# A graph and linear attention layer on one core: another order of the key features, the edge product and what consumes them

**Trace summary.** The page is one execution under the profiler, slowest core; times in us unless marked ns, Lnnn a source line. Parts: engine busy times, 40 slices in busy tenths (PEclk is TensorE's granted clock), DMA queues, the critical chain, the costliest instruction groups (busy, mean ns, idle before and its releaser), DMA issues.

```text
span 3795.1 us, 80138 instructions
## 1 busy us (share of the span) xinstructions
PE 3434.4 (90%) x20662; PEld 1749.1 (46%) x20662; DVE 2429.1 (64%) x5411; ACT 1208.5 (32%) x2194; POOL 2177.2 (57%) x2217
## 2 busy tenths in 40 slices
PE   6459999999999999889999999999999999999899
PEld 2225554544555545444444444434443444434455
DVE  5555555555555555457777777777777777775776
ACT  0334333334333333222222212222222212222776
POOL 1105777777777777756666666666665666651000
PEclk9679999999999999899999999999999999999999
DMA  2111111111111111147676776767776776763453
GB/s 87 61 56 47 60 57 57 48 58 47 47 47 58 58 47 47 35 128 223 207 221 202 227 227 204 221 210 227 213 222 195 228 230 205 217 211 128 154 192 144
DMA packets 243623, 526.89 MB, mean 139 GB/s; under 512 B 78388, under 2 KB 78516, under 8 KB 238968
## 3 DMA queue, kind: packets, MB, share of 16 engines
q0 software_dynamic: 124928, 303.70, 27.7%
q1 hardware_dynamic: 91704, 155.89, 11.6%
q10 hardware_dynamic: 26688, 63.97, 4.8%
HBM read 418.74 MB, written 104.66 MB: 138 GB/s over the span
## 4 chain that ended last, share of the span: by engine, by line
PE 53%; DVE 15%; issue 15%; DMA 6%; SPq 4%; ACT 4%; DVEq 2%; POOL 1%; ACTq 0%; POOLq 0%
PE ps L1457 19%; PE ps L1558 7%; PE ps L1646 5%; PE ps L1736 3%; PE ps L1869 3%; PE ps L1655 3%; DMA agg_d<-arena 2%; PE ps L1792 2%; DMA arena<-in_x 2%; DVE nmax L1262 2%; PE ps L1534 2%; PE ps L1474 1%; DMA arena<-h_d,slots 1%; DVE arena L1179 1%; DVE slots L1064 1%
## 5 line engine op out<-in xcount | busy, mean ns | idle before, releaser
L638 POOL DMA_INDIRECT arena<-h_d,slots x1152 | 1133.1, 984 | 639.5 <-issue 322.3
L630 POOL DMA_INDIRECT slots_d<-edge x1024 | 1003.0, 980 | 466.3 <-issue 337.3
L1190 DVE SCALAR_TENSOR_TENSOR arena<-arena,keep,ps 128x512 f32<-128x512 f32 x576 | 427.8, 743 | 237.3 <-PE ps L1646 114.4
L1646 PE MATMUL ps<-arena 128*64 128x512 f16 x3456 | 467.4, 386 | 49.4 <-DVE arena L1179 40.6
L1457 PE MATMUL ps<-arena 128*128 128x512 f16 x1536 | 357.8, 387 | 30.4 <-ACT arena L723 28.9
L1457 PE MATMUL ps<-arena,w_s 128*128 128x512 f16 x1536 | 354.8, 382 | 23.8 <-DVE arena L1342 22.4
L1179 DVE SCALAR_TENSOR_TENSOR arena<-lane_ids,slots 128x128 f16<-128x128 f32 x1156 | 352.7, 346 | 0.2 <-DVE slots L1358 0.2
L1655 PE MATMUL ps<-w_s,arena 128*128 128x512 f16 x1536 | 349.4, 380 | 2.0 <-DVE arena L1342 1.2
L1646 PEld LDWEIGHTS ps<-arena 128*64 128x64 f16 x3456 | 155.1, 109 | 277.4 <-DVE arena L1179 100.0
L753 ACT ACTIVATE arena<-ps 128x512 f32<-128x512 f32 x256 | 138.6, 595 | 439.3 <-PE ps L1727 439.3
L1558 PE MATMUL ps<-arena 128*128 128x65 f32 x2048 | 259.9, 289 | 11.7 <-DVE kv L1084 11.7
(11 more groups left out here) (235 smaller groups left out, 4516.0 us busy)
## 6 DMA issues: line engine op xcount, KB each, us to landing
arena<-h_d,slots POOLq DMA_INDIRECT x1152
agg_d<-arena SPq DMA_DIRECT2D x129, 128.0 KB
arena<-in_x SPq DMA_DIRECT2D x16, 1024.0 KB
xn_d<-arena SPq DMA_DIRECT2D x16, 1024.0 KB, 4.3
qT_d<-arena SPq DMA_DIRECT2D x16, 1024.0 KB, 3.9
h_d<-arena SPq DMA_DIRECT2D x16, 1024.0 KB
slots_d<-edge POOLq DMA_INDIRECT x1024
arena<-in_x ACTq DMA_DIRECT2D x16, 1024.0 KB, 11.2
```

The source lines that it names most:

```text
L630: pool.indirect_dma_start(out=slots_d, out_offset=bass.IndirectOffsetOnAxis(ap=addr[:, c:c + 1], axis=0), in_=rec[:, c, :], in_offset=None ...
L638: pool.indirect_dma_start(out=ring[:, gr % GS, t, :], out_offset=None, in_=h_d, in_offset=bass.IndirectOffsetOnAxis(ap=slots[:, gr * GT + ...
L1190: vec.scalar_tensor_tensor(acc[:, k % AR, :], acc[:, (k - 1) % AR, :], keep[:, bass.ds(s, 1)], ps[:, SEG0 + k % 2, :], ALU.mult, ALU.add). ...
L1646: ins = mm(ps[u * LANES:(u + 1) * LANES, SEG0 + k % 2, :], oh[:, k % 2 * SUP + u, p, :], ring[:, gr % GS, k % GSUP * SUP + u, q * D:(q + 1 ...
```

**Starting point.**

| what | before |
|---|---|
| median time, us | 3798.75 |
| profiled execution, time and span, us | 3796.83 and 3795.1 |
| TensorE busy in the span, us and share | 3434.4, 90% |
| VectorE | 2429.1, 64% |
| ScalarE | 1208.5, 32% |
| GpSimd | 2177.2, 57% |
| stage 413 to 1562 us (phase A): TensorE, VectorE, ScalarE, GpSimd busy, us | 1061.03, 618.88, 436.73, 850.82 of 1149.00 |
| stage 1562 to 1700 us (start of phase B): the same | 106.00, 63.18, 37.22, 89.22 of 138.00 |

**Computes.**

```
xn = layernorm(x)
h  = layernorm(xn) * g1 + be1
q, k, v = split(h @ Wqkv + bqkv)               # 8 heads of 64
k' = exp(k @ Pmat - max(k @ Pmat)) / sqrt(256)  # 256 features a head
kv = k'^T v ;  k_sum = sum(k') + 1e-6
msgs = edge_weight * (xn @ weight^T)[src] ; out = segment_sum(msgs, dst)
# then: attention with q', projection, MLP, sum, a second two-layer FFN
```

**Patch.** Within each pair the order was: features of tiles 0 and 1, features of tiles 2 and 3, rank product, edge product, rank product. Now it is: features of tiles 0 and 1, rank product, edge product, rank product, features of tiles 2 and 3. The table of bank uses, the exponentials on ScalarE and the maxima, rank reductions and low parts on VectorE follow the same order. No instruction is added or removed.

```diff
--- before.py
+++ after.py
@@ -92,7 +92,7 @@
 
 
 MM_A = order_of(some("q") + some("k") + some("v")
-                + [u for h in range(PAIRS) for u in [("e", 4 * h + t) for t in range(NT)] + [("g", h)]])
+                + [u for h in range(PAIRS) for u in [("e", 4 * h), ("e", 4 * h + 1), ("g", h), ("e", 4 * h + 2), ("e", 4 * h + 3)]])
 HL_B0 = 0
 FU = MS
 
@@ -715,8 +715,8 @@
                                  ACT.Copy, scale=1.0 / WS).then_inc(v_made, 1)
                 if not last:
                     make_z(i + 1)
-                for h in range(PAIRS):
-                    for t in range(NT):
+                def exps(h, half):
+                    for t in half:
                         m = NT * h + t
                         hold(act, max_made, i * MS + (m + 1))
                         for e in range(2):
@@ -724,11 +724,14 @@
                                                mm_bank(MM_A["e", m])[:, e * NF:(e + 1) * NF], ACT.Exp,
                                                bias=nmax[:, m, e:e + 1])
                         ins.then_inc(exp_made, 1)
+                for h in range(PAIRS):
+                    exps(h, (0, 1))
                     if h == 0 and not first:
                         hold(act, h_stored, i * 16)
                     act.wait_ge(mm_full, mm_a(i, ("g", h)))
                     a.activation(hb[:, h, 0, :], mm_bank(MM_A["g", h]), ACT.Copy, scale=invs[:, par, h:h + 1])\
                         .then_inc(ga_hi, 1)
+                    exps(h, (2, 3))
                     if h in (1, 2) and not last:
                         for k in range(2 * h - 2, 2 * h):
                             zt_high_a(i + 1, 1 - par, k)
@@ -1121,21 +1124,18 @@
                     vec.tensor_reduce(nmax[:, m, :], mm_bank(MM_A["e", m]).rearrange("p (e f) -> p e f", e=2),
                                       X, ALU.max, negate=True).then_inc(max_made, 1)
                 for h in range(PAIRS):
-                    if h:
-                        g_low(h - 1)
-                        rank(i, RANK_E[h - 1][1])
                     maxima(h, 0)
                     maxima(h, 1)
+                    rank(i, RANK_E[h][0])
                     if h >= 2:
                         kv_add(i, h - 2)
                         if not last:
                             zt_low_a(i + 1, 1 - par, 2 * h - 4)
                             zt_low_a(i + 1, 1 - par, 2 * h - 3)
+                    g_low(h)
                     maxima(h, 2)
                     maxima(h, 3)
-                    rank(i, RANK_E[h][0])
-                rank(i, RANK_E[PAIRS - 1][1])
-                g_low(PAIRS - 1)
+                    rank(i, RANK_E[h][1])
                 kv_add(i, PAIRS - 2)
                 hold(dve, rank_free, i * SORT_STEPS + (SORT_STEPS + 1))
                 link(vec.tensor_scalar(posi, pos, -OWN, RANK_UNIT, ALU.add, ALU.mult))
@@ -1608,13 +1608,15 @@
                     rank(i, RANK_V[t])
                 pe.wait_ge(qk_lo, i * 8 + 8)
                 for h in range(PAIRS):
-                    for t in range(0, NT, 2):
+                    def half_features(t):
                         features(e_banks(i, NT * h + t), lambda tt, rows, p: kT[rows, p, h, (t + tt) * P:(t + tt + 1) * P])
+                    half_features(0)
                     rank(i, RANK_E[h][0])
                     bank = a_bank(("g", h), i)
                     mm3(bank, [(both(zT[par], k, slice(h * P, (h + 1) * P)), both(wg_s, k, al)) for k in range(KB)])\
                         .then_inc(mm_full, 1)
                     rank(i, RANK_E[h][1])
+                    half_features(2)
                     if h:
                         kv_product(i, h - 1)
                     if h in (1, 2) and not last:
```

**After the run.** Run time went down by 0.93%.

| | before | after |
|---|---|---|
| median, us (runs) | 3803.13 (6) | 3773.99 (6) |
| lowest and highest, us | 3794.14 to 3820.29 | 3760.76 to 3779.28 |
| profiled execution, time and span, us | 3796.83, 3795.1 | 3773.30, 3771.6 |
| ratio of the times, 95% interval | | 0.9907, 0.9886 to 0.9929 |

The changed kernel is 29.1 us faster by the medians, 23.5 us by the profiled executions and 35 us by the ratio (27 to 43 us over its interval). Against the median of three, 3798.75 us, that the forecast started from, it is 24.8 us faster.

What follows compares the result with a forecast made beforehand. GpSimd's scatter stream was taken to set when phase B starts its sums: about 3.7 us from earlier addresses and 10.6 us of waits end it some 14 us earlier, so 3798.75 - 14 gives 3785 us, 8 in 10 between 3771 and 3797.

Steps and rivals of the forecast that it cites:

- The forecast of 14 us: Whole kernel: the scatter stream ends some 14 us earlier and everything behind moves by that, from 3798.75 to 3785 us.
- its last step: From scatter stream to phase B: everything behind the stream, TensorE's sums included, moves by the stream's 14 us.
- TensorE gains 3 to 4 us per chunk, 55 us in all.: Phase A: nearly all of 4.1 us of waits per chunk goes, less a new wait; some 55 us in 16 chunks.
- The forecast new wait of the rank product: Phase A, first pair: a microsecond's wait for the rank reduction behind the second half's maxima, with no v product before it.
- The wait for the low part: Phase A: TensorE's 5.6 us in 13 chunks for the edge product's low part, counted among waits that should nearly all go.
- The scatter stream runs at almost the same pace and caps the gain.: Phase A: GpSimd's scatters run beside TensorE at almost the same pace and set when phase B can start its sums.
- The stream ends 14 us earlier.: GpSimd's scatters: first addresses about 3.7 us earlier, about 10.6 us of later waits gone; first gather at about 1660 us.
- The way up that the forecast named: GpSimd's scatters: gaps shrink with less traffic beside them, and up to 30 us come through; no separate chance given.
- the stated range: Whole kernel's time: 8 times in 10 between 3771 and 3797 us.
- Everything behind moves with the stream; the shorter distance from gather to sum may add 2 us.: Start of phase B: all behind the stream moves by 14 us; a shorter distance from gather to sum may add 2 us.
- TensorE will wait about 40 us.: Start of phase B: TensorE arrives some 55 us earlier and waits about 40 us for gathered rows.
- A slower clock after the wait may take some back.: First sums of phase B: a slower TensorE clock after the wait may take as much as 2 us.

**Why the prediction was wrong: the seam between the phases was bound by TensorE before, and by GpSimd only after the change.**

The main cause of the measured gain is this. In phase A the new order takes about 3.7 us per chunk away from TensorE, which brings it 57.6 us earlier to the first sum of edge rows in phase B (1688.6 us before; in the changed kernel it begins to wait at 1631.0 us). GpSimd's 1024 scatters, which must end before any row can be gathered, end only 22.4 us earlier. TensorE therefore stands 27.0 us at its first sum, and about half of its gain is lost there. The first sum still comes 30.5 us earlier, and the median falls by 29.1 us. In a second execution of each kernel TensorE gained 43.7 us, the stream 18.7 us, the wait was 16.4 us and the first sum came 27.3 us earlier. Where the stream did not hold TensorE, the new order was worth more: 51.1 us by the medians (26 to 58 us by the ratios) with an eighth of the scatters left out in both orders, and 43.7 us with six matmuls added per chunk in both orders.

The forecast of 14 us had the wait and its cause right. It failed in its last step, which let the first sum move by what the stream moves and no more. At the first sum it was 16.5 us short (14 against 30.5 us), from two terms: the stream's end, 8.4 us too small, and the lead that the rows had over TensorE before the change, 8.1 us, which it left out of the sum.

Point by point:

- *TensorE gains 3 to 4 us per chunk, 55 us in all.* Right: the waits for the exponentials, 47.5 us in 13 chunks, vanished, and the last addresses came 61.0 us earlier, 3.7 us per chunk once the first have come. In the second executions it was 43.4 us and 2.8 us per chunk, with 89 us at the half clock in place of 68. The forecast new wait of the rank product came too, smaller: from 14.5 to 22.9 us in 13 chunks, 0.65 us per chunk. The wait for the low part was to go and stayed, 6.1 us where it had been 5.6.
- *The scatter stream runs at almost the same pace and caps the gain.* Right in kind: its last start moved by 22.4 us while the last addresses moved by 61.0 us.
- *The stream ends 14 us earlier.* Too small by 8.4 us. The forecast had two terms, 3.7 us from earlier first addresses and 10.6 us of waits for addresses. The first measured 5.3 us in this pair of traces (310.4 to 305.0 us), the second 10.6 us as forecast. To these came 6.5 us that the forecast had held constant: 4.1 us less in the other long gaps between scatters and 2.4 us less in scatters that took longer than their usual 0.957 us. In the second pair of traces the four terms were 1.6, 8.7, 2.8 and 5.7 us, and the last start moved by 18.7 us. The way up that the forecast named, GpSimd's gaps shrinking until up to 30 us come through, is thus a small part of what happened: the usual gap stayed at 0.30 us. That the measured time lies near the low end of the stated range owes more to the next point than to that way.
- *Everything behind moves with the stream; the shorter distance from gather to sum may add 2 us.* This is the step that failed. The distance from the first gather to the first sum was 14.3 us before, and the forecast treated it as the time that rows need, but for 2 us at most that it did not add up. It was 6.2 us when TensorE really waited for rows, and 5.9 us in the second execution. The kernel before was thus bound by TensorE at this place, with the rows some 8 us early; by the traces they had landed 7.4 and 7.7 us before the first sum in its two executions. Two changes to the kernel before agree: removing scatters in the old order, whose stream then ended 24.8 us earlier, left its time the same (ratio 1.0008, 0.9993 to 1.0024), and slowing TensorE in phase A until its first sum came 33.6 us later made it 34.1 us slower. The gain is the 22.4 us by which the stream ended earlier and the 8.1 us that TensorE had been behind it, not the first alone. The row before said so: what ended the idle time before the first sum was VectorE, after 0.60 us, and not a transfer.
- *TensorE will wait about 40 us.* It waited 27.0 and 16.4 us in two executions; too large because of the 8 us above and because the stream ended earlier than forecast, and smaller still in the second execution, in which TensorE arrived 11.9 us later.
- *A slower clock after the wait may take some back.* It did. In the changed kernel the half clock was granted from 1633.2 to 1663.9 us, most of it during the wait, and the first six matmuls of a sum took 1.49 us where 0.84 us is usual, the twelve after them 4.90 us where 2.76 us is usual. From the first sum to the second passed 6.3 us where 3.5 us is usual, so 2.8 us were lost (1.5 us in the second execution). Here the lead over the kernel before fell from the 30.5 us at the first sum to 27.8 us at that chunk's transposes for the MLP.
- *Behind the seam nothing more was forecast.* The lead was 28.6 us at the transposes of the twelfth chunk of phase B, 21.6 us at those of the fourteenth and 23.5 us at the end; from the thirteenth chunk's to the fourteenth's it took 127.0 us, and 121.3 us before. The second executions lost about as much there (24.2 to 18.0 us). Why is not settled, and no run here was made for it.

The Trainium skill has a possible reason for the shorter scatters: its page "DMA: Bandwidth & Descriptors", section "SWDGE vs HWDGE vs iDMA", says that GpSimd writes descriptor rings in SBUF state that VectorE locks it out of in a two-port mode. The traces show that scatters over 1.1 us became rarer, 57 and 54 of 1024 after against 69 and 78 before. But with six matmuls added per chunk the old order had only 53, so the order of the work is not all of it; no run here shows the cause, nor in which mode VectorE ran.

**What to carry to other kernels.**

Where two streams meet at a seam, ask which of them arrives last today, and by how much the other is early; that lead is part of what a faster late stream brings. Who is last is read from what ended the idle time at the first instruction that needs both, and by how much from when the other's data landed (7.4 us earlier here), not from the distance between the two streams' starts (14.3 us). And a gain on the busiest engine is worth no more than the next stream's room: here 57.6 us of TensorE (43.7 us in the second executions) met a scatter stream with 22.4 us to give (18.7 us) and 8 us of lead.

**What the runs showed of the hardware.**

Six more matmuls per chunk, 1.3 us at the full clock, cost TensorE 2.5 to 3.0 us per chunk with the new order and 1.8 to 2.2 us with the old one. From 400 to 1500 us, the stretches at 1.2 GHz (granted clock 0.50) came to 68 and 89 us in the two executions of the changed kernel and to 113 us with the added matmuls; with the old order they came to 68 and 61 us, and to 85 us with the matmuls. One execution of a kernel thus differs from the next by up to 20 us in this, and each kernel with added matmuls was profiled once. Most of the stretches begin at the end of a chunk, in the products with v (128x65, float32, two times 32 of them with a 0.73 us wait between), and in the kernel with the added matmuls each of the 13 chunk ends in view had one, where the changed kernel missed some. From that kernel's timeline, one such end:

```profile
803.89 3.79 PE L1558 MATMUL ps<-arena 128*128 128x65 f32 x32
...
808.40 5.90 PE L1558 MATMUL ps<-arena 128*128 128x65 f32 x32 [0.73 <-DVE kv L1087]
814.42 7.66 PE L1457 MATMUL ps<-slots,arena 128*128 128x512 f16 x30
```

The second 32 products take 5.90 us in place of 3.79 us, and the 30 matmuls after them 7.66 us, where 24 take 5.35 us at the full clock and 30 would take 6.7 us. The granted clock was 1.00 from 800 to 808 us and 0.50 from 812 to 816 us. The Trainium skill, in "TensorE: Matmul & The Clock Gate", section "What's actually happening", says that the half clock is the default and that activity releases it. The two levels, 1.00 and 0.50 of the full clock, agree; that more matmuls brought more of the half clock here is not what its rule by itself would suggest, and it was only seen, not taken apart.

GpSimd's stream has a pace of its own: with no wait for addresses beyond its usual gap, 1024 scatters took 1337 us in two executions of the changed kernel, 1.31 us each, of which 0.96 us is the usual transfer and 0.30 us the usual gap. Most of the rest is a gap of about 3 us after every 113 scatters and a longer transfer in between.
